# Two-layer graph network on one core: VectorE's one-hot compares set one at a time between its steps on PSUM

## The chip, the core and the metric

The kernel is one program on one NeuronCore of a Trainium2 chip. Its time is the device time of an execution in microseconds (us); lower is better. Of the core's engines, TensorE (PE in the profile; PEld its weight loads) multiplies matrices, VectorE (DVE), ScalarE (ACT) and GpSimd (POOL) do the rest, SyncE (SP) issues transfers. Each engine works through its own queue strictly in order and waits on semaphores where another engine's result is needed. Results of TensorE land in PSUM, all other on-chip data is in SBUF.

## What is computed

The inputs are 12,500 nodes of 64 features, 400,000 edges sorted by their target `dst`, and 32 features per edge.

```python
# layer 0
x_t = leaky_relu(x @ W1n + b1n, 0.1) @ W2n + b2n
e_t = leaky_relu(edge_attr @ W1e + b1e, 0.1) @ W2e + b2e
agg = segment_sum(x_t[src] * e_t * dp_scale, dst)
h   = layernorm(x + agg * res_w) * gamma + beta
x   = layernorm(x + h)
# layer 1: two hops with normalised degrees, self loops added
for _ in range(2):
    h = segment_sum(edge_weight[:, None] * h[col], row)
out = layernorm(x + h @ W.T + b)
```

## The kernel before

The edges are taken in 125 groups of 3,200: 25 tiles of 128 edges. A group runs in four steps, s = 0 to 3, of 8, 8, 8 and 1 tiles. The first 5.5 ms are these groups; the rest is the two hops of layer 1, which multiply a dense matrix of edge counts (98 blocks of 128 nodes square) with node rows.

In each group two jobs run side by side.

**The messages of layer 0.** For step s, TensorE makes the hidden layer (`layer1`, line 837) in a PSUM bank, ScalarE writes its sloped copy (`make_slope`, 652), VectorE takes the maximum with it (`leaky`, 1145, reads PSUM), and TensorE makes the edge vectors (`layer2`, lines 850 and 856, with a short 860 for step 3). VectorE multiplies them in PSUM by the gathered node rows (`message`, 1156). The product is then cut into three bf16 parts, alternating between ScalarE and VectorE: ScalarE copies the high part (`make_high`, 657), VectorE subtracts it (`make_rest`, 1161), ScalarE copies the middle part (`make_mid`, 661), VectorE writes the low part (`make_low`, 1166). Hidden layers are made two steps ahead. `sum_by_node` (line 425) multiplies the parts of a group with one-hot marks (`mark_and_add`, 377 to 409) and sums them by node, once for each block of nodes that the group visits; this is done at the start of the next group. The node rows come by 25 indirect transfers per group that GpSimd issues (`gather_nodes`, 573), with one more for the indices (`gather_tiles`, 581).

**The edge counts for layer 1.** Each group also makes one block of 128 rows of the count matrix, in eight batches, j = 0 to 7, of 16 rows. For a batch VectorE writes two one-hot tensors by comparing an iota with digits of the edges' source nodes: the high digit into `HOH` (128x1568 bf16), the low digit into `LOH` (128x2048 bf16), both on line 1189 and both with all operands in SBUF. TensorE multiplies them (`count_rows`, 869) in four parts of four matmuls, alternating between the two banks of `compared`, and ScalarE copies each part out (`copy_counts`, 670). `HOH` and `LOH` hold two batches, so the compares of batch j must wait until batch j - 2 has been counted:

```python
if j >= 2:
    e.wait_ge(s_vb, bank_use(g, j - 2, V // VB - 1) + 1)
```

Below, H0 and L0 are the high and the low compare of batch 0, and so on; sixteen compares a group. The order of every engine is written out by hand. TensorE's, within a group: `layer2` of steps 0 and 1; counts 6 and 7 of the group before; the sum of the group before; `layer1` of steps 2 and 3; counts 0 and 1; `layer2` of steps 2 and 3; counts 2 and 3; two transposes of keys; `layer1` of the next group's steps 0 and 1 (called 4 and 5 below); counts 4 and 5. ScalarE's: the copies of counts 6 and 7 of the group before; high 0 and 1; slopes 2 and 3; copies of count 0; middle 0 and 1; copies of counts 1 and 2; high 2 and 3; copies of count 3; the keys; slopes 4 and 5; copies of count 4; middle 2 and 3; copies of count 5.

Of the kernel before, what the change touches and what calls it, by code (L numbers as in the profile page):

```python
# [5 lines left out]
def gnn_two_layers(nc, x, x_t, src, dst, src_t, dst_t, edge_attr, W1n, b1n, W2n, b2n, W1e, b1e, W2e, b2e,  # L6
                   res_w, dp_scale, gamma, beta, W, b, out):
    f32, i32, bf16, u8 = mybir.dt.float32, mybir.dt.int32, mybir.dt.bfloat16, mybir.dt.uint8
    ALU, ACT, AX = mybir.AluOpType, mybir.ActivationFunctionType, mybir.AxisListType

    P = 128
# [9 lines left out]
    B = -(-N // P)  # L21
# [24 lines left out]
    V = 16  # L46
# [10 lines left out]
    with ctx:  # L57
        def sb(name, shape, dt=f32):
            return ctx.enter_context(nc.sbuf_tensor(name, shape, dt))

        def sem(name):
            return ctx.enter_context(nc.semaphore(name))
# [39 lines left out]
        def place_in_arena(words):  # L102
            at[0] += words
            return arena[:, at[0] - words:at[0]]
# [4 lines left out]
        pairs = place_in_arena(2 * 2 * P).bitcast(bf16).rearrange("p (q c v t) -> p q c v t", q=2, c=2, t=2)  # L109
# [16 lines left out]
        HOH = U_flat[:, 0:V * P].bitcast(bf16).rearrange("p (q v e) -> p q v e", q=2, e=P)  # L126
        LOH = U_flat[:, V * P:2 * V * P].bitcast(bf16).rearrange("p (q v e) -> p q v e", q=2, e=P)
# [13 lines left out]
        iota_b = sb("iota_b", [P, P], bf16)  # L141
        iota_share = sb("iota_share", [P, P], bf16)
# [111 lines left out]
        s_oh = sem("digits_of_batch_marked")  # L254
# [32 lines left out]
        def step(g, s):  # L287
            return g * S + s

        def through(n):  # L290
            return n + (1 + BIAS)
# [7 lines left out]
        def ahead(g, q, s):  # L299
            if s < S:  # L300
                return g, q, s
            return None if isinstance(g, int) and g == G - 1 else (g + 1, 1 - q, s - S)

        def messages_of(s):
            return edge_out(s)[:, 0:W_OF[s] * D].rearrange("p (k f) -> p k f", f=D)

        def tiles(s):
            return slice(Q * s, Q * s + W_OF[s])
# [10 lines left out]
        def group_before(i, g, q):  # L319
            return None if isinstance(g, int) and g == 0 else (g - 1, 1 - q)  # L320


        def builds(g):
            return not isinstance(g, int) or 0 < g < G - 1

        def leaves(g):
            return not isinstance(g, int) or g > 1

        def turns(g):
            return not isinstance(g, int) or g < G - 1  # L330

        def bank_use(g, j, c):
            return g * USES - USES + 2 + (j * (V // VB) + (2 if j >= 4 else 0) + c)
# [36 lines left out]
        def mark_and_add(e, regs, g, q, which, ids, table, width):  # L370
            seen, last_blk, last_row, last_g = regs
            lo, hi = block_range(e, g, which)
            with e.Fori(lo, hi + 1) as blk:
                n = e.snap(seen)
                blk = a_block(blk)
                e.wait_ge(s_marks[S - 1], n + 1)
                nc.vector.scalar_tensor_tensor(out=window[:, :], in0=iota_b[:, :], scalar=first_place[:, bass.ds(g, 1)],
                                               in1=iota_share[:, :], op0=ALU.is_lt, op1=ALU.add)
                nc.vector.tensor_scalar(local[:, q, :, :],
                                        ids[:, bass.ds(g * K, K)].unsqueeze(2).to_broadcast([P, K, 2]),  # L380
                                        block0[:, bass.ds(blk, 1)], 1.0 / P, ALU.subtract, ALU.mult)\
                    .then_inc(s_local, 1)
                add_last(e, n, last_blk, last_row, last_g, table, width)
                e.wait_ge(s_local, n + 1)
                for s in range(S):
                    e.wait_ge(s_used[s], n + 1)
                    w = W_OF[s]
                    nc.vector.tensor_tensor(  # L388
                        OH[:, tiles(s), :].rearrange("p k (e t) -> p k e t", t=2),
                        window[:, :].rearrange("p (e t) -> p e t", t=2).unsqueeze(1).to_broadcast([P, w, P // 2, 2]),  # L390
                        local[:, q, tiles(s), :].unsqueeze(2).to_broadcast([P, w, P // 2, 2]),
                        ALU.is_equal).then_inc(s_marks[s], 1)
                e.reg_mov(last_row, q)
                e.reg_mov(last_blk, blk)
                e.reg_mov(last_g, g)
                e.reg_add(seen, seen, 1)
# [608 lines left out]
        def _(e):  # L1005
# [100 lines left out]
            for n in range(7):  # L1106
                d, now, to = 1 << n, 1 + n % 2, 2 - n % 2
# [33 lines left out]
            def leaky(g, s):  # L1141
                parts, cols = (P, 4 * P) if W_OF[s] == Q else (D, P)
                e.wait_ge(s_eb, through(step(g, s)))
                e.wait_ge(s_l2, through(step(g, s) - 2))
                nc.vector.scalar_tensor_tensor(  # L1145
                    out=hidden_sb[0:parts, s % 2, 0:cols], in0=hidden(s)[0:parts, 0:cols], scalar=b1e_c[0:parts, :],
                    in1=sloped[0:parts, s % 2, 0:cols], op0=ALU.add, op1=ALU.max).then_inc(s_lk, 1)
# [4 lines left out]
            def message(i, g, q, s):  # L1152
                w = W_OF[s]
                e.wait_ge(s_l2, through(step(g, s)))
                e.wait_ge(s_rows[q][s], (i + 1) * (16 * w))
                nc.vector.tensor_tensor(messages_of(s), messages_of(s), rows[:, q, tiles(s), :], ALU.mult)\
                    .then_inc(s_msg, 1)

            def make_rest(g, q, s):
                e.wait_ge(s_high, through(step(g, s)))  # L1160
                nc.vector.tensor_tensor(messages_of(s), messages_of(s), parts_2[:, q, tiles(s), 0, 0:D], ALU.subtract)\
                    .then_inc(s_rest, 1)

            def make_low(g, q, s):
                e.wait_ge(s_mid, through(step(g, s)))
                nc.vector.tensor_tensor(parts_2[:, q, tiles(s), 2, 0:D], messages_of(s), parts_2[:, q, tiles(s), 1, 0:D],
                                        ALU.subtract).then_inc(s_low, 1)

            def leaky_ahead(g, q, s):
                if (t := ahead(g, q, s)) is not None:  # L1170
                    leaky(t[0], t[2])
# [4 lines left out]
                                               in1=trow[:, q, P:P + P // 2].bitcast(bf16),  # L1176
                                               op0=ALU.not_equal, op1=ALU.add).then_inc(s_key, 1)

            def mark_digits(g, q, j):
                if not builds(g):  # L1180
                    return
                if j == 0:
                    e.wait_ge(s_pair, g * 1)
                if j >= 2:
                    e.wait_ge(s_vb, bank_use(g, j - 2, V // VB - 1) + 1)
                elif leaves(g):
                    e.wait_ge(s_vb, bank_use(g - 1, j + BATCHES_OF - 2, V // VB - 1) + 1)
                for c, (to, iota, w) in enumerate(((HOH, iota_share, B), (LOH, iota_b, P))):
                    ins = nc.vector.tensor_tensor(  # L1189
                        to[:, j % 2, :, 0:w].rearrange("p v (e t) -> p v e t", t=2),  # L1190
                        iota[:, 0:w].rearrange("p (e t) -> p e t", t=2).unsqueeze(1).to_broadcast([P, V, w // 2, 2]),
                        pairs[:, 1 - q, c, V * j:V * (j + 1), :].unsqueeze(2).to_broadcast([P, V, w // 2, 2]),
                        ALU.is_equal)
                ins.then_inc(s_oh, 1)

            def group_work(i, g, q):
                if (t := group_before(i, g, q)) is not None:
                    mark_and_add(e, regs, *t, 0, dst_i, tab, D + 1)
                for s in (0, 2):
                    message(i, g, q, s)  # L1200
                    message(i, g, q, s + 1)
                    mark_digits(g, q, 2 * s)
                    make_rest(g, q, s)
                    make_rest(g, q, s + 1)
                    leaky_ahead(g, q, s + 2)
                    leaky_ahead(g, q, s + 3)
                    mark_digits(g, q, 2 * s + 1)
                    make_low(g, q, s)
                    make_low(g, q, s + 1)
                    mark_digits(g, q, 2 * s + 2)  # L1210
                    if s == 0 and turns(g):
                        make_key(i, g, q)
                    mark_digits(g, q, 2 * s + 3)
            over_groups(e, group_work, apart=1)
            mark_and_add(e, regs, G - 1, 0, 0, dst_i, tab, D + 1)

# [190 lines left out]
```

## Time and profile before

| | us |
|---|---|
| median of three runs | 7788.01 (7785.67 to 7794.85) |
| the profiled execution's own time | 7779.99 |
| its span in the trace | 7778.2 |
| TensorE busy | 6382.4 |
| VectorE busy | 4906.1 |
| ScalarE busy | 4392.0 |
| GpSimd busy | 3990.8 |

A timeline row gives the start in us from the span's start, the duration, the engine, the line and the tensors, the number of instructions merged into it, and in brackets how long the engine had been idle before it and who ended that. Consecutive VectorE instructions overlap a little in the records, so the distance from start to start is what an instruction costs in a queue that never runs dry. The granted TensorE clock (PEclk) is 1.00 at 2.4 GHz and 0.50 at 1.2 GHz.

### The profile page before, as it was taken

Reading aid. Unit: us, or ns where it says so; the run is one execution under the profiler, and the core shown is the slowest. Engines: PE = TensorE matmul, PEld = TensorE weight load, DVE = VectorE, ACT = ScalarE, POOL = GpSimd, SP = SyncE. Lnnn points to the kernel's source line nnn. Section 1 sums busy time; section 2 is a strip of 40 time slices with the busy share of each in tenths; the row PEclk is TensorE's granted clock in tenths of the full one; section 3 lists DMA queues with packets and bytes.
Section 4 is the critical chain, followed back from the end, with each engine's and each line's share of the span. In section 5 each row is a group of like instructions: output and inputs, shape, how many; then the busy total and the mean of one; then the engine's idle time right before and its main releaser. Section 6 shows DMA issues by size and latency. Waiting matters only on the chain.

```text
span 7778.2 us, 153799 instructions
## 1 busy us (share of the span) xinstructions
PE 6382.4 (82%) x51112; PEld 5089.6 (65%) x51113; DVE 4906.1 (63%) x6884; ACT 4392.0 (56%) x6632; POOL 3990.8 (51%) x3315
## 2 busy tenths in 40 slices
PE   7677777777777777777777777777389999999998
PEld 4455555555555555555555555555389999999998
DVE  3666766676667666767667767677745454555554
ACT  1455555555555555555555555555257767666665
POOL 0788888888888888888766666665010000100000
PEclk9666666666666666667777767777699999999999
DMA  3344344334433443343433433433266666666665
GB/s 113 66 76 71 71 76 76 70 72 76 76 70 72 76 76 70 72 76 66 75 65 64 74 64 64 71 67 58 70 182 197 191 192 198 201 182 187 187 190 160
DMA packets 1979707, 809.65 MB, mean 104 GB/s; under 512 B 1680075, under 2 KB 1906563, under 8 KB 1978995
## 3 DMA queue, kind: packets, MB, share of 16 engines
q1 hardware_dynamic: 1845056, 677.46, 38.1%
q0 software_dynamic: 107552, 121.32, 7.3%
q10 hardware_dynamic: 27018, 9.90, 0.5%
q8 instruction: 36, 0.59, 0.0%
q14 instruction: 45, 0.37, 0.0%
HBM read 590.00 MB, written 218.34 MB: 104 GB/s over the span
## 4 chain that ended last, share of the span: by engine, by line
PE 65%; ACT 13%; DVE 11%; issue 8%; DMA 1%; POOL 1%; ACTq 0%; DVEq 0%; SPq 0%; POOLq 0%
PE bank L934 14%; PE compared L869 10%; PE bank L856 9%; ACT arena L670 8%; PE sums L425 7%; PE compared L934 7%; DVE U L1189 7%; PE bank L837 6%; PE sums L934 3%; PE bank L850 3%; ACT U L652 3%; DVE U L1145 1%; PE bank L860 1%; ACT H L657 1%; DMA arena<-counts 1%
## 5 line engine op out<-in xcount | busy, mean ns | idle before, releaser
L573 POOL DMA_INDIRECT arena<-node_rows,arena x3125 | 3799.8, 1216 | 1444.8 <-issue 941.6
L670 ACT ACTIVATE arena<-compared 98x512 uint8<-98x512 f32 x3936 | 2139.3, 594 | 1267.5 <-PE compared L869 1256.1
L869 PE MATMUL compared<-U 128*128 128x128 bf16 x15744 | 1781.1, 265 | 917.3 <-ACT arena L670 468.4
L869 PEld LDWEIGHTS compared<-U 128*128 128x128 bf16 x15744 | 1189.5, 117 | 1507.8 <-ACT arena L670 1327.2
L738 ACT ACTIVATE arena<-arena 128x1792 bf16<-128x1792 uint8 x868 | 1470.2, 1697 | 702.3 <-DMA arena<-counts 365.3
L1278 DVE CAST arena<-arena 128x1792 bf16<-128x1792 uint8 x868 | 947.2, 1094 | 994.5 <-PE sums L934 629.8
L934 PE MATMUL bank<-arena 128*128 x13888 | 1446.8, 248 | 0.0
L1189 DVE TENSOR_TENSOR U<-iota_b,arena 128x2048 bf16<-128x2048 bf16 x984 | 1194.1, 1213 | 0.0
L934 PEld LDWEIGHTS bank<-arena 128*128 128x128 bf16 x13888 | 1186.7, 99 | 2.2
L934 PE MATMUL compared<-arena 128*128 x6944 | 1150.2, 248 | 41.4 <-DMA arena<-hop_parts,first_dst 25.6
L1189 DVE TENSOR_TENSOR U<-iota_share,arena 128x1568 bf16<-128x1568 bf16 x984 | 950.0, 965 | 241.9 <-PE compared L869 241.9
L1145 DVE SCALAR_TENSOR_TENSOR U<-bank,b1e_c,U 128x512 f32<-128x512 f32 x500 | 312.7, 646 | 940.2 <-ACT U L652 937.9
L856 PE MATMUL bank<-w2e,U 128*128 128x128 f32 x3000 | 771.8, 438 | 0.0
L856 PEld LDWEIGHTS bank<-w2e,U 128*128 128x128 f32 x3000 | 663.9, 326 | 160.9 <-issue 160.9
L652 ACT ACTIVATE U<-bank,b1e_slope 128x512 f32<-128x512 f32 x500 | 288.5, 603 | 788.4 <-PE bank L837 737.4
L600 POOL DMA_INDIRECT arena<-hop_parts,first_dst x50 | 60.9, 1218 | 1291.5 <-DMA hop_parts<-arena 1276.8
L934 PEld LDWEIGHTS compared<-arena 128*128 128x128 bf16 x6944 | 627.9, 98 | 53.8 <-issue 52.0
L837 PE MATMUL bank<-arena,w1e 128*128 128x256 f32 x1500 | 611.1, 570 | 10.0 <-DVEq L1137 10.0
L425 PE MATMUL sums<-H,arena 128*128 128x198 bf16 x4275 | 596.4, 320 | 17.0 <-DVE arena L388 17.0
L934 PE MATMUL sums<-arena 128*128 x3472 | 573.8, 247 | 0.0
L425 PEld LDWEIGHTS sums<-H,arena 128*128 128x128 bf16 x4275 | 514.9, 127 | 71.5 <-DVE arena L388 24.7
L837 PEld LDWEIGHTS bank<-arena,w1e 128*128 128x128 f32 x1500 | 407.8, 289 | 108.9 <-DVEq L1137 10.2
(193 smaller groups left out, 3905.6 us busy)
## 6 DMA issues: line engine op xcount, KB each, us to landing
arena<-counts SPq DMA_DIRECT2D x1736, 224.0 KB, 2.6
counts<-arena SPq DMA_DIRECT2D x124, 1568.0 KB, 6.9
arena<-in_edge_attr SPq DMA_DIRECT2D x125, 448.0 KB, 9.6
arena<-node_rows,arena POOLq DMA_INDIRECT x3125, 2.5
hop_parts<-arena ACTq DMA_DIRECT2D x14, 672.0 KB, 5.0
arena<-in_x_t SPq DMA_DIRECT2D x13, 256.0 KB, 2.7
node_rows<-H SPq DMA_DIRECT2D x1, 3136.0 KB, 16.5
edge_rows<-arena SPq DMA_DIRECT2D x1, 3125.0 KB
```

The costliest lines, as they stand in the source:

```text
L425: mm = nc.tensor.matmul(sums[:, q, 0:3 * PW], OH[:, k, :], parts[:, k, :, :].rearrange("p t f -> p (t f)"), start=False, stop=False)
L573: e.indirect_dma_start(out=rows[:, q, k, :], out_offset=None, in_=node_rows, in_offset=bass.IndirectOffsetOnAxis(ap=src_i[:, t:t + 1], axi ...
L652: nc.scalar.activation(sloped[0:parts, s % 2, 0:cols], hidden(s)[0:parts, 0:cols], ACT.Identity, bias=b1e_slope[0:parts, :], scale=SLOPE). ...
L670: nc.scalar.activation(stage[0:B, k, v:v + VB, :].rearrange("p v n -> p (v n)"), compared[0:B, c % 2, :], ACT.Copy).then_inc(s_ev, 1)
L738: nc.scalar.activation(ring[:, a, :, :], raw[:, a, :, :], ACT.Copy).then_inc(s_conv[a], 1)
L837: mm = nc.tensor.matmul(o[:, h * 2 * P:(h + 1) * 2 * P], w1e[:, h, :], ea[:, q, 2 * s:2 * s + 2, :].rearrange("p s e -> p (s e)"), start=T ...
L856: mm = nc.tensor.matmul(o[:, to:to + 2 * D], hidden_sb[:, s % 2, of:of + P], w2e[:, :, :].rearrange("p t f -> p (t f)"), start=False, stop ...
L869: mm = nc.tensor.matmul(compared[:, c % 2, n * P:(n + 1) * P], HOH[:, j % 2, VB * c + n, :], LOH[:, j % 2, VB * c + n, :], start=True, sto ...
L934: mm = nc.tensor.matmul(o, ring[:, a, b, :], moving, start=False, stop=False)
L1145: nc.vector.scalar_tensor_tensor(out=hidden_sb[0:parts, s % 2, 0:cols], in0=hidden(s)[0:parts, 0:cols], scalar=b1e_c[0:parts, :], in1=slop ...
L1189: ins = nc.vector.tensor_tensor(to[:, j % 2, :, 0:w].rearrange("p v (e t) -> p v e t", t=2), iota[:, 0:w].rearrange("p (e t) -> p e t", t= ...
L1278: nc.vector.tensor_copy(ring[:, a, :, :], raw[:, a, :, :]).then_inc(s_conv[a], 1)
```

## The change

`mark_digits` is split into `mark_high` (the waits and the H compare) and `mark_low` (the L compare, which signals that the batch is marked). The sixteen compares themselves are unchanged; only VectorE's order is. Where both compares of a batch, or of two batches, stood together behind a pair of PSUM steps, one compare now stands after each PSUM step. The wait of batch j comes with H, and so ahead of the PSUM step that follows it.

```diff
-            def mark_digits(g, q, j):
+            def mark_high(g, q, j):
                 if not builds(g):
                     return
...
-                for c, (to, iota, w) in enumerate(((HOH, iota_share, B), (LOH, iota_b, P))):
-                    ins = nc.vector.tensor_tensor(
...
-                ins.then_inc(s_oh, 1)
+                mark_digit(q, j, 0, HOH, iota_share, B)
+
+            def mark_low(g, q, j):
+                if builds(g):
+                    mark_digit(q, j, 1, LOH, iota_b, P).then_inc(s_oh, 1)
+
+            def mark_digit(q, j, c, to, iota, w):
+                return nc.vector.tensor_tensor(
...
                 for s in (0, 2):
                     message(i, g, q, s)
+                    mark_high(g, q, 2 * s)
                     message(i, g, q, s + 1)
-                    mark_digits(g, q, 2 * s)
+                    mark_low(g, q, 2 * s)
                     make_rest(g, q, s)
+                    mark_high(g, q, 2 * s + 1)
                     make_rest(g, q, s + 1)
+                    mark_low(g, q, 2 * s + 1)
                     leaky_ahead(g, q, s + 2)
+                    mark_high(g, q, 2 * s + 2)
                     leaky_ahead(g, q, s + 3)
-                    mark_digits(g, q, 2 * s + 1)
+                    mark_low(g, q, 2 * s + 2)
                     make_low(g, q, s)
+                    mark_high(g, q, 2 * s + 3)
                     make_low(g, q, s + 1)
-                    mark_digits(g, q, 2 * s + 2)
                     if s == 0 and turns(g):
                         make_key(i, g, q)
-                    mark_digits(g, q, 2 * s + 3)
+                    mark_low(g, q, 2 * s + 3)
```

VectorE's order in the two halves of a group (msg = `message`, lk = `leaky`):

```
before, first half:  msg0 msg1 H0 L0 rest0 rest1 lk2 lk3 H1 L1 low0 low1 H2 L2 key H3 L3
after,  first half:  msg0 H0 msg1 L0 rest0 H1 rest1 L1 lk2 H2 lk3 L2 low0 H3 low1 key L3
before, second half: msg2 msg3 H4 L4 rest2 rest3 lk4 lk5 H5 L5 low2 low3 H6 L6 H7 L7
after,  second half: msg2 H4 msg3 L4 rest2 H5 rest3 L5 lk4 H6 lk5 L6 low2 H7 low3 L7
```

## Rows read from the trace of the kernel before

**Rows 1.** The page: busy time of each engine; shares of the chain that ended last.
```profile
PE 6382.4 (82%) x51112; PEld 5089.6 (65%) x51113; DVE 4906.1 (63%) x6884; ACT 4392.0 (56%) x6632; POOL 3990.8 (51%) x3315
...
PE 65%; ACT 13%; DVE 11%; issue 8%; DMA 1%; POOL 1%; ACTq 0%; DVEq 0%; SPq 0%; POOLq 0%
```

**Rows 2.** Windows: stretch, length, VectorE's instructions of line 1175, then of line 404.
```profile
300.00:3400.00 3100.00, 25.24 (x75) 0.67 0.41 74
3400.00:5430.00 2030.00, 15.50 (x46) 0.72 0.38 68
...
3400.00:5430.00 2030.00, 31.51 (x89) 0.72 0.38 68
```

**Rows 3.** Waits from 800 to 3400 us: total us, times, longest.
```profile
DVE U L1145 <- ACT U L652: 579.6, 190, 4.5
POOL arena L573 <- issue: 483.9, 1588, 0.3
...
PE compared L869 <- DVE U L1189: 196.3, 126, 1.6
DVE U L1189 <- PE compared L869: 142.2, 127, 1.8
```

**Rows 4.** VectorE's timeline in one group that visits one block.
```profile
3069.26 1.00 DVE L1145 SCALAR_TENSOR_TENSOR U<-bank,b1e_c,U 128x512 f32<-128x512 f32 x2 [4.51 <-ACT U L652]
3070.18 0.96 DVE L1189 TENSOR_TENSOR U<-iota_share,arena 128x1568 bf16<-128x1568 bf16 x1
3071.07 1.21 DVE L1189 TENSOR_TENSOR U<-iota_b,arena 128x2048 bf16<-128x2048 bf16 x1
3072.20 1.27 DVE L1166 TENSOR_TENSOR H<-bank,H 128x512 bf16<-128x512 f32 x2
...
3080.26 0.98 DVE L1189 TENSOR_TENSOR U<-iota_share,arena 128x1568 bf16<-128x1568 bf16 x1 [1.74 <-PE compared L869]
...
3088.51 0.75 DVE L1145 SCALAR_TENSOR_TENSOR U<-bank,b1e_c,U 128x512 f32<-128x512 f32 x1 [0.80 <-ACT U L652]
```

**Rows 5.** TensorE's timeline in the same group.
```profile
3063.30 3.96 PE L425 MATMUL sums<-H,arena 128*128 128x198 bf16 x25
...
3070.01 0.88 PE L869 MATMUL compared<-U 128*128 128x128 bf16 x8 [0.60 <-ACT arena L670]
...
3073.49 1.09 PE L869 MATMUL compared<-U 128*128 128x128 bf16 x8 [0.47 <-ACT arena L670]
3074.52 0.60 PE L850 MATMUL bank<-b2e,ones_b 3*128 3x512 bf16 x1
...
3088.93 0.88 PE L869 MATMUL compared<-U 128*128 128x128 bf16 x8 [0.90 <-ACT arena L670]
...
3093.73 0.60 PE L850 MATMUL bank<-b2e,ones_b 3*128 3x512 bf16 x1
```

**Rows 6.** ScalarE's timeline in the same group.
```profile
3071.42 1.08 ACT L661 ACTIVATE H<-bank 128x512 bf16<-128x512 f32 x2
...
3080.76 0.70 ACT L657 ACTIVATE H<-bank 128x512 bf16<-128x512 f32 x2
```

**Rows 7.** GpSimd: lines from 800 to 3400 us; one gather of the group's timeline.
```profile
L573 POOL DMA_INDIRECT arena<-node_rows,arena x1588 | 2036.9, 1283 | 483.9 <-issue 483.9
...
3073.40 5.20 POOL L573 DMA_INDIRECT arena<-node_rows,arena  x1 [0.30 <-issue]
```

**Rows 8.** Timeline of a group that visits two blocks.
```profile
4413.49 2.34 PE L425 MATMUL sums<-H,arena 128*128 128x198 bf16 x25
...
4423.73 1.00 DVE L1145 SCALAR_TENSOR_TENSOR U<-bank,b1e_c,U 128x512 f32<-128x512 f32 x2
...
4428.78 0.60 PE L850 MATMUL bank<-b2e,ones_b 3*128 3x512 bf16 x1
```

**Rows 9.** Windows: engines' busy time, then PEclk, DMA share, GB/s.
```profile
3063.50:3066.70 3.20, 3.20 (x22) 2.91 (x21) 1.25 (x2) 0.41 (x1) 2.59 (x3) 0.50 0.77 124
...
4408.30:4418.40 10.10, 6.66 (x70) 4.87 (x70) 3.69 (x11) 4.33 (x8) 7.72 (x8) 1.00 0.45 74
```

More of the change, by code:

```diff
@@ L1187, in mark_digits @@
                     e.wait_ge(s_vb, bank_use(g - 1, j + BATCHES_OF - 2, V // VB - 1) + 1)
-                for c, (to, iota, w) in enumerate(((HOH, iota_share, B), (LOH, iota_b, P))):
-                    ins = nc.vector.tensor_tensor(
[L1190 to L1193, printed above, removed]
-                ins.then_inc(s_oh, 1)
+                mark_digit(q, j, 0, HOH, iota_share, B)
[4 more added lines that the diff above has]
+                return nc.vector.tensor_tensor(
+                    to[:, j % 2, :, 0:w].rearrange("p v (e t) -> p v e t", t=2),
+                    iota[:, 0:w].rearrange("p (e t) -> p e t", t=2).unsqueeze(1).to_broadcast([P, V, w // 2, 2]),
+                    pairs[:, 1 - q, c, V * j:V * (j + 1), :].unsqueeze(2).to_broadcast([P, V, w // 2, 2]),
+                    ALU.is_equal)
             def group_work(i, g, q):
```

## The prediction

> **What bounds the kernel now.** I read the page first, for which engine carries the time. TensorE is busy for 82% of the span and is 65% of the chain that ended last; VectorE is 63% busy and 11% of the chain [rows 1]. Only the groups are touched by the change, so next I sized them. Line 1175 runs once a group: 75 times in the first 3100 us, or 41.3 us a group, and 46 times in the next 2030 us, or 44.1 us a group; in that second stretch line 404, which runs once a visit, counts 89, so these groups mostly visit two blocks [rows 2]. The steady one-visit groups repeat within about 0.1 us of 41.0. I take 78 groups of the first kind and 45 of the second.
>
> The waits of the steady stretch from 800 to 3400 us (some 63 groups) say where an edit of VectorE's order can count. TensorE waits for a compare 126 times, 196.3 us in all: twice a group, 1.56 us each [rows 3]. These are the two spots where VectorE reaches H1/L1 and H5/L5 late, after the leaky pair, while TensorE has finished counts 0 and 4. That is the stall the change can remove. In the other direction H waits for a count 127 times, 142.2 us, and leaky waits for ScalarE for 579.6 us: VectorE has idle time ahead of the leaky pair into which compares can move [rows 3].
>
> **What an alternation costs by itself.** Starts in an unbroken queue: H costs 3071.07 - 3070.18 = 0.89, L costs 3072.20 - 3071.07 = 1.13, a 512-column PSUM step 0.60 to 0.67 (half of 1.27; leaky 0.75 less the overlap), the short step of 64 columns about 0.25 (leaky pair 3069.26 to 3070.18 is 0.92, less 0.67) [rows 4]. The step from SBUF to PSUM at 3072.20 shows the same overlap of about 0.08 as the one from H to L, so I charge nothing for switching. If that cover were gone, sixteen switches at 0.08 would be 1.3 us of VectorE's time a group, of which only those between the waits below would be on the path. The number of instructions is the same.
>
> **First half of a one-visit group.** *Removed:* the 1.56 us wait of count 1. H1 and L1 now run around rest1, in the 4.51 us idle before leaky 2 [rows 4], so count 1 can start when count 0 ends at 3070.01 + 0.88 = 3070.89 [rows 5]. It does not gain 1.56: its last two parts need ScalarE's copies of its first two, and ScalarE must do the middle pair first, 3071.42 to 3072.50 [rows 6]. Then one copy of 0.59 (an estimate from the pace of such copies), so the last two parts start at about 3073.05 instead of 3073.49, and `layer2` of step 2 at about 3074.08 instead of 3074.52 [rows 5]. Gain 0.44.
> *Added:* a new wait ahead of leaky 3 and all behind it. H2 needs count 0: leaky 2 ends at about 3069.95, H2 starts at 3070.93. Then H2 0.89, leaky 3 0.25, L2 1.13, low0 0.68: low0 is done at 3073.88. `layer2` of step 2 needs it at 3074.08. It fits, with 0.2 to spare. H3 then waits for count 1 and low1 stands behind it, done near 3075.6, but `layer2` of step 3 wants it only 2.5 us after step 2.
> *Moved:* msg3 goes behind H4, and H4 waits for count 2 (it started at 3080.26 [rows 4], just as count 2 ended). msg3 is now over at 3080.26 + 0.90 + 0.21 = 3081.37, with about 0.06 for the signal 3081.43. ScalarE's high 3 started at 3080.76 + 0.49 = 3081.25 [rows 6], so it and the copies of count 3 behind it, which TensorE waits for, are late by 0.18. GpSimd also waits for msg3 before it reuses the rows, but the rows that it then fetches are wanted two groups on. Net gain of the half: 0.44 - 0.18 = 0.26.
>
> **Second half.** *Removed:* the wait of count 5. *Added:* H6 waits for count 4, over at 3088.93 + 0.88 = 3089.81 [rows 5], and leaky 5, which ran at 3088.51 [rows 4], stands behind it. The chain is H6 at 3089.85, leaky 5 at 3090.74, L6 at 3091.41, low2 at 3092.54, done 3093.2. Count 5 itself could be over by about 3092.6, so low2 is what `layer2` of step 0 waits for: about 3093.25 instead of 3093.73 [rows 5]. Gain 0.48. H7 and low3 behind it end by 3094.3 and are wanted at 3095.8.
> So a one-visit group gains 0.26 + 0.48 = 0.74 us, and 78 of them 58 us.
>
> **Two-visit groups.** Here the second sum holds VectorE back, and from msg0 to the leaky pair it has no idle time: leaky 2 starts at 4423.73 without a wait worth the name [rows 8]. Before low0 ends it now has H2 and L2 to do as well, 2.02 us. By the same sums low0 would be done at about 4429.15, and `layer2` of step 2, which began at 4428.78 [rows 8], begins at 4429.17: a loss of 0.39 where the other groups gain 0.44. With 0.18 for msg3 and the 0.48 of the second half: a loss of 0.09, 4 us over 45 groups.
>
> **The sum.** 58 - 4 = 54 us. The profiled execution took 7779.99 us, 1.8 outside its span of 7778.2, and lies 8 us below the median of 7788.01. 7780 - 54 = 7726 for a profiled one, 7734 for the median: 0.7% faster. Nothing behind the groups is touched.
>
> **GpSimd.** From 800 to 3400 us it never waits for a semaphore: 1588 gathers at 1.283 busy and 0.30 of issue, one behind another [rows 7, 3], which with the index gathers fills the whole stretch. But it is slowed by the compares: most gathers take about 0.94, and one in each group takes 5.20, from 3073.40, when H2 starts, through L2, the key, H3 and L3 until msg2 reads PSUM [rows 7]. Others take up to 2.2. The excess over 0.94 is 0.34 x 25 = 8.5 us a group. With a PSUM step behind every compare no gather can be held longer than a compare, so I expect 3 to 6 us and a GpSimd that gets ahead and then waits.
> The Trainium skill, "SBUF — State Buffer", says that GpSimd and VectorE share a pair of ports under an exclusive lock, and that the loser is fully blocked until the VectorE instruction is over; the row of 5.20 agrees that a gather is blocked whole, and goes further, for five VectorE instructions pass. By this rule the change serves the gathers. That changes my sum only if gathers pace the groups, and no engine in the rows waits for them.
>
> **Rivals.**
> 1. *The clock takes the gain back.* TensorE's 25 matmuls of a sum take 3.96 us in the one-visit group [rows 5], at a granted clock of 0.50 (1.2 GHz), and 2.34 us in the two-visit group [rows 8], at 1.00 (2.4 GHz) [rows 9]. The groups repeat to 0.1 us with the clock's pattern fixed to the work. If the work starts earlier against the clock's changes, a stretch now at 2.4 GHz may fall to 1.2. It needs to cost only 0.7 of a group's 41 us to leave nothing. Time 7788. For it: how exactly the groups repeat. Against: the dearest pieces run at 1.2 GHz already.
> 2. *The clock adds to the gain.* The sum moves into a stretch at 2.4 GHz: another 1.6 us in 78 groups, 126 us, 7608.
> 3. *Gathers paced the groups after all.* Then up to 3 us a group comes free, 78 x 3 = 234: about 7550. Against it: no wait for a gather.
> 4. *Slower: low0 and low2 come late everywhere.* In one-visit groups low0 has 0.2 us to spare and low2 sets `layer2` already. If the switches cost 0.08 each or count 0 ends later, the H wait ahead of the leaky steps decides: as soon as low0 is 0.7 late and low2 0.5 late, the gain is gone. With the two-visit loss of 0.57 in the first half of all 123 groups and nothing won in the second, 70 us are lost: 7858.
> 5. *Nothing moves*, since TensorE's stall turns into an equal wait for ScalarE's copies or for low: within the same numbers as the first rival, and counted with it.
>
> **Chances.** My forecast 0.45 (7734); clock takes it back, or stall replaced one for one, 0.28 (7788); clock adds 0.09; gathers 0.03; slower 0.15. No change means within 0.2% of 7788, 16 us, about what can be told from no change here. Faster 0.57, same 0.27, slower 0.16. Alone, the forecast has 7700 to 7765, from 0.35 to 1.1 us a one-visit group. The range has to reach over the unchanged time and a small loss, and toward the clock's gift: 7640 to 7800.
>
> **What would show it.** After: TensorE's waits for L1189 gone from the one-visit stretch, or a tenth; in their place waits of line 850 for L1166, about 0.4 to 0.7 once a group, and the two-visit groups with one more. VectorE's waits for a count rise, now at H2, H6 and H4, and its wait for ScalarE ahead of leaky 2 shrinks by about 2 us. One-visit groups at 40.2 us. The gathers' mean below 1.2, no more 5.2, and waits of GpSimd for line 1156 in the first stretch. Wrong if the groups keep 41.0 with other clock levels on the sum and `layer1`, or if line 850 starts later than 3074.5 did against the count before it.

## The result and the profile after

The changed kernel takes 7498.82 us (median of 8 runs, 7494.73 to 7501.93) against 7793.54 us (8 runs, 7785.67 to 7802.85): a ratio of 0.9622 with a 95% interval of 0.9611 to 0.9632. I had forecast 7734 with a range of 7640 to 7800. The sign was right; the gain is 295 us where I had 54, and the time lies outside the range.

The page of the changed kernel, beside [rows 1]: busy time of each engine, then the shares of the chain.

```profile
PE 6073.2 (81%) x51112; PEld 4813.0 (64%) x51113; DVE 4924.8 (66%) x6884; ACT 4383.5 (58%) x6632; POOL 3739.3 (50%) x3315
...
PE 55%; DVE 14%; ACT 14%; issue 12%; DMA 3%; POOL 1%; ACTq 1%; DVEq 0%; SPq 0%; POOLq 0%
```

The same instructions ran. VectorE's busy time is the same to 0.4%, so single compares cost nothing by themselves; TensorE's is 309 us less, and nothing was taken from TensorE. Its work ran faster.

Where the time came from, by windows of the changed kernel that count line 1175 (once a group), as in [rows 2]:

```profile
300.00:3150.00 2850.00, 27.34 (x76) 0.77 0.45 80
3150.00:5140.00 1990.00, 14.93 (x45) 0.76 0.38 68
```

The granted clock of the first stretch rose from 0.67 to 0.77. A count in a window is off by up to one group at its ends, so the starts of the key's instruction say more: the 1st, the 79th and the last (124th), before and after.

```profile
215.21 0.35 DVE L1175 SCALAR_TENSOR_TENSOR key<-arena,row_dst 128x128 bf16<-128x128 f32 x1 [8.52 <-DMA arena<-edge_rows,row_tile]
...
3403.11 0.33 DVE L1175 SCALAR_TENSOR_TENSOR key<-arena,row_dst 128x128 bf16<-128x128 f32 x1
...
5419.86 0.33 DVE L1175 SCALAR_TENSOR_TENSOR key<-arena,row_dst 128x128 bf16<-128x128 f32 x1
```

```profile
214.99 0.35 DVE L1175 SCALAR_TENSOR_TENSOR key<-arena,row_dst 128x128 bf16<-128x128 f32 x1 [8.46 <-DMA arena<-edge_rows,row_tile]
...
3143.19 0.35 DVE L1175 SCALAR_TENSOR_TENSOR key<-arena,row_dst 128x128 bf16<-128x128 f32 x1 [1.77 <-DMA arena<-edge_rows,row_tile]
...
5130.73 0.33 DVE L1175 SCALAR_TENSOR_TENSOR key<-arena,row_dst 128x128 bf16<-128x128 f32 x1
```

The first 78 groups, nearly all one-visit, went from 40.9 to 37.5 us each and gave 260 us. The other 45, nearly all two-visit, went from 44.8 to 44.2 us each and gave 29 us. The spans differ by 283 us, so most of the gain came from one kind of group, but the two-visit groups gained as well.

Now TensorE's timeline in one such group of the changed kernel, with the start of the next sum, beside [rows 5]:

```profile
2004.18 2.34 PE L425 MATMUL sums<-H,arena 128*128 128x198 bf16 x25
...
2009.28 0.88 PE L869 MATMUL compared<-U 128*128 128x128 bf16 x8 [0.60 <-ACT arena L670]
...
2012.32 1.10 PE L869 MATMUL compared<-U 128*128 128x128 bf16 x8 [1.07 <-ACT arena L670]
2013.34 0.60 PE L850 MATMUL bank<-b2e,ones_b 3*128 3x512 bf16 x1
...
2027.97 0.89 PE L869 MATMUL compared<-U 128*128 128x128 bf16 x8 [0.90 <-ACT arena L670]
...
2032.40 0.37 PE L850 MATMUL bank<-b2e,ones_b 3*128 3x512 bf16 x1 [0.89 <-DVE H L1166]
2032.71 1.67 PE L856 MATMUL bank<-w2e,U 128*128 128x128 f32 x8
...
2036.66 0.61 PE L869 MATMUL compared<-U 128*128 128x128 bf16 x8
...
2041.75 2.34 PE L425 MATMUL sums<-H,arena 128*128 128x198 bf16 x25
```

And from the kernel before, the stretch that follows [rows 5]:

```profile
3094.26 2.08 PE L856 MATMUL bank<-w2e,U 128*128 128x128 f32 x8
...
3098.67 1.06 PE L869 MATMUL compared<-U 128*128 128x128 bf16 x8
...
3104.16 2.17 PE L425 MATMUL sums<-H,arena 128*128 128x198 bf16 x13
```

(The last row shows only the 13 of 25 matmuls that fell into its window.) In us, cut at the same instructions, a group compares like this; a row of eight matmuls of line 869 is two of a count's four parts:

| from, to | before | after | change | forecast |
|---|---|---|---|---|
| start of the sum to the last two parts of count 0 | 6.71 | 5.10 | -1.61 | 0 |
| to `layer2` of step 2 | 4.51 | 4.06 | -0.45 | -0.44 |
| to the last two parts of count 4 | 14.41 | 14.63 | +0.22 | +0.18 |
| to `layer2` of the next step 0 | 4.80 | 4.43 | -0.37 | -0.48 |
| to the next sum | 10.43 | 9.35 | -1.08 | 0 |
| sum | 40.86 | 37.57 | -3.29 | -0.74 |

The three stretches that the change reorders came out within 0.11 us of the forecast. The other 2.7 us lie in the two stretches for which I had forecast nothing. The sum of 25 matmuls takes 2.34 us instead of 3.96, `layer2` of step 0 1.67 instead of 2.08, and count 6 begins with 0.61 us for eight matmuls instead of 1.06. That is the clock, as the windows of the changed kernel show (columns as in [rows 9]):

```profile
2004.20:2006.50 2.30, 2.30 (x27) 2.14 (x26) 2.19 (x4) 0.57 (x2) 1.69 (x3) 1.00 0.65 106
...
2036.80:2050.30 13.50, 9.52 (x94) 6.38 (x91) 10.84 (x16) 10.24 (x20) 10.76 (x10) 1.00 0.63 99
2050.50:2064.00 13.50, 11.98 (x58) 8.41 (x57) 9.50 (x14) 7.30 (x15) 10.76 (x10) 0.50 0.52 106
```

The sum now runs at 1.00 (2.4 GHz), where it ran at 0.50 in [rows 9]. The engine is at 2.4 GHz from count 6 through the sum to the first parts of count 1 without a break.

The waits from 800 to 3000 us of the changed kernel (59 groups), beside [rows 3]:

```profile
DVE U L1195 <- PE compared L869: 236.2, 343, 2.2
DVE U L1145 <- ACT U L652: 142.6, 117, 1.6
DVE key L1175 <- DMA arena<-edge_rows,row_tile: 104.4, 59, 1.9
...
PE bank L850 <- DVE H L1166: 49.0, 58, 0.9
```

TensorE no longer waits for a compare; it waits once a group, 0.84 us, for low2. VectorE waits 4.0 us a group for counts instead of 2.3, and 2.4 for ScalarE ahead of the leaky steps instead of 9.2. One wait is new: 1.77 us in every group for the index gather ahead of the key. GpSimd's gathers:

```profile
L573 POOL DMA_INDIRECT arena<-node_rows,arena x1465 | 1681.3, 1148 | 446.4 <-issue 446.4
```

Their mean fell from 1.283 to 1.148 us, an excess over 0.94 of 5.1 us a group instead of 8.5, but GpSimd still never waits for the message: the group became shorter by 3.4 us too.

### The profile page after: what moved, and what is told of

Same layout as the page of the kernel before. It is cut to its first block, busy times and chain, and to the rows that moved or that the text cites. A ratio compares the mean times of both kernels' runs of the same rounds, so it can differ in the third digit from the quotient of the medians.

```text
span 7495.5 us, 153799 instructions
## 1 busy us (share of the span) xinstructions
PE 6073.2 (81%) x51112; PEld 4813.0 (64%) x51113; DVE 4924.8 (66%) x6884; ACT 4383.5 (58%) x6632; POOL 3739.3 (50%) x3315
## 4 chain that ended last, share of the span: by engine, by line
PE 55%; DVE 14%; ACT 14%; issue 12%; DMA 3%; POOL 1%; ACTq 1%; DVEq 0%; SPq 0%; POOLq 0%
PE bank L934 13%; ACT arena L670 11%; PE bank L856 9%; PE compared L934 7%; PE compared L869 6%; PE bank L837 5%; DVE U L1195 5%; PE sums L425 4%; PE sums L934 3%; PE bank L850 3%; DMA arena<-counts 2%; DVE U L1145 2%; DVE H L1166 1%; DVE bank L1156 1%; ACT arena L738 1%
## 5 line engine op out<-in xcount | busy, mean ns | idle before, releaser
L573 POOL DMA_INDIRECT arena<-node_rows,arena x3125 | 3550.1, 1136 | 1411.0 <-issue 939.7
L869 PE MATMUL compared<-U 128*128 128x128 bf16 x15744 | 1663.3, 246 | 801.5 <-ACT arena L670 685.2
L869 PEld LDWEIGHTS compared<-U 128*128 128x128 bf16 x15744 | 1067.1, 109 | 1406.4 <-ACT arena L670 1261.8
L856 PE MATMUL bank<-w2e,U 128*128 128x128 f32 x3000 | 720.1, 416 | 0.0
L856 PEld LDWEIGHTS bank<-w2e,U 128*128 128x128 f32 x3000 | 615.7, 304 | 142.0 <-issue 142.0
L425 PE MATMUL sums<-H,arena 128*128 128x198 bf16 x4275 | 466.4, 272 | 16.9 <-DVE arena L388 16.9
L657 ACT ACTIVATE H<-bank 128x512 bf16<-128x512 f32 x500 | 242.3, 503 | 391.4 <-DVE bank L1156 383.4
```

Of the source, the lines that this page charges most:

```text
L425: mm = nc.tensor.matmul(sums[:, q, 0:3 * PW], OH[:, k, :], parts[:, k, :, :].rearrange("p t f -> p (t f)"), start=False, stop=False)
L573: e.indirect_dma_start(out=rows[:, q, k, :], out_offset=None, in_=node_rows, in_offset=bass.IndirectOffsetOnAxis(ap=src_i[:, t:t + 1], axi ...
L856: mm = nc.tensor.matmul(o[:, to:to + 2 * D], hidden_sb[:, s % 2, of:of + P], w2e[:, :, :].rearrange("p t f -> p (t f)"), start=False, stop ...
L869: mm = nc.tensor.matmul(compared[:, c % 2, n * P:(n + 1) * P], HOH[:, j % 2, VB * c + n, :], LOH[:, j % 2, VB * c + n, :], start=True, sto ...
```

## The experiments

A group's length below is that of one-visit groups, from the count of the key's line in the stretch from 300 to 3100 us, with the granted clock of that stretch. Total is the median. Ratios are to the kernel before on the same chip. The runs of e9 lie 1.3% apart (7325 to 7418 us), and its trace is of the fastest.

| kernel | total, us | ratio (95%) | us a group | PEclk |
|---|---|---|---|---|
| before | 7793.54 | 1 | 41.2 (68) | 0.67 |
| after | 7498.82 | 0.9622 (0.9611 to 0.9632) | 37.8 (74) | 0.77 |
| e1 pairs ahead | 7427.68 | 0.9522 (0.9505 to 0.9539) | 37.3 (75) | 0.74 |
| e2 single, late | 7555.96 | 0.9691 (0.9674 to 0.9709) | 37.8 (74) | 0.75 |
| e3 before, fewer gathers | 7792.58 | one run | 41.2 (68) | 0.67 |
| e4 after, fewer gathers | 7493.97 | one run | 37.8 (74) | 0.77 |
| e5 before, filled | 7515.23 | 0.9641 (0.9618 to 0.9663) | 39.4 (71) | 0.83 |
| e6 after, 6 zeros a sum | 7632.7 | 0.979 (0.9771 to 0.981) | 39.4 (71) | 0.72 |
| e7 after, 16 zeros a sum | 7812.6 | 1.0026 (1.0014 to 1.0039) | 39.4 (71) | 0.74 |
| e8 before, 6 zeros a sum | 7879.4 | 1.0107 (1.0087 to 1.0127) | 40.6 (69) | 0.69 |
| e9 after, filled | 7393.15 | 0.9501 (0.9481 to 0.9521) | 37.3 (75) | 0.84 |
| e10 pairs ahead, filled | 7195.86 | 0.9234 (0.9219 to 0.925) | 36.8 (76) | 0.87 |
| e11 first half only | 7714.62 | 0.9909 (0.989 to 0.9927) | 39.4 (71) | 0.70 |
| e12 second half only | 7649.97 | 0.9813 (0.9795 to 0.9832) | 40.0 (70) | 0.72 |
| e13 before, filled, fewer gathers | 7183.68 | 0.9214 (0.9159 to 0.9268) | 35.0 (80) | 0.89 |
| e14 after, filled, fewer gathers | 7287.88 | 0.9347 (0.9298 to 0.9397) | 35.9 (78) | 0.86 |
| e15 pairs, filled, fewer gathers | 6998.92 | 0.8977 (0.8938 to 0.9015) | 34.6 (81) | 0.90 |

### e1: the stall removed, the pairs kept

Against VectorE's order of before:

```diff
                     make_rest(g, q, s + 1)
+                    mark_high(g, q, 2 * s + 1)
+                    mark_low(g, q, 2 * s + 1)
                     leaky_ahead(g, q, s + 2)
                     leaky_ahead(g, q, s + 3)
-                    mark_digits(g, q, 2 * s + 1)
```

> The sixteen compares stay in pairs (H then L at once); only H1 L1 and H5 L5 go ahead of the leaky pair, so that no count waits for a compare. The long hold of a gather over H2 L2 key H3 L3 stays possible. Stall and clock theory: TensorE's two stalls of 1.56 us a group go, the work meets the clock otherwise, and the groups that visit one block fall from 41.0 us to 37.5 to 39 us, total 7500 to 7620. Gather theory (single compares matter because gathers are held less): groups stay near 41, total above 7740. By sums of waits alone (0.7 us a group): about 7730.

7427.68 us: more than the change itself wins, with the compares in pairs. Spreading them one by one is not what made the kernel faster. From 800 to 3200 us TensorE waits for a compare once, for 0.3 us in all, and VectorE's own waits are these:

```profile
DVE U L1195 <- PE compared L869: 83.9, 64, 1.4
DVE U L1145 <- ACT U L652: 219.9, 187, 2.3
```

H's waits for a count, 4.0 us a group in the changed kernel, are 1.3 here: H2, H4 and H6 stand later in the queue, behind both PSUM steps of their pair.

### e2: single compares, the stall kept

Against the changed kernel:

```diff
                     make_rest(g, q, s)
-                    mark_high(g, q, 2 * s + 1)
                     make_rest(g, q, s + 1)
-                    mark_low(g, q, 2 * s + 1)
                     leaky_ahead(g, q, s + 2)
-                    mark_high(g, q, 2 * s + 2)
+                    mark_high(g, q, 2 * s + 1)
                     leaky_ahead(g, q, s + 3)
-                    mark_low(g, q, 2 * s + 2)
+                    mark_low(g, q, 2 * s + 1)
```

(H2 then stands behind low0, L2 behind low1, H3 and L3 behind the key.)

> The compares are spread one by one between steps on PSUM, but H1 and H5 stay behind the first leaky step, as before the change, so counts 1 and 5 still wait for a compare by about 1.5 us or more. Gather theory: most of the gain stays, groups of 38 us, about 7550. Stall and clock theory: the groups stay at 41 us or within 0.7 us of it, 7730 to 7850.

7555.96 us, against what I expected of the stall. Its rows from 800 to 3000 us:

```profile
PE compared L869 <- DVE U L1195: 147.3, 117, 1.5
...
L425 PE MATMUL sums<-H,arena 128*128 128x198 bf16 x1475 | 138.2, 249 | 0.0
```

TensorE still waits twice a group for a compare, 1.26 us each, and yet the groups take 37.8 us instead of 41.2. The matmuls of the sum take 249 ns each, as in the changed kernel, where before they took 350. So the stall was not the price of the slow group, and its removal not the condition of the fast one. The total stays 57 us above the changed kernel's because the two-visit groups have a mean of 45.5 us here. By its time alone this run would have spoken for the gathers; the next two speak against them.

### e3 and e4: fewer gathers

```diff
-                for k in range(K):
+                for k in range(K if g < 2 else 2 * Q):
...
-                e.wait_ge(s_rows[q][s], (i + 1) * (16 * w))
+                e.wait_ge(s_rows[q][s], (i + 1) * (16 * w) if s < 2 else 16 * w)
```

> VectorE's order of before; from group 2 on only the 16 gathers of steps 0 and 1 are made, and steps 2 and 3 multiply by the rows of groups 0 and 1, so layer 0's sums are not the reference's. Gather theory (gathers paced the groups): one-visit groups fall well below 41.0 us, total under 7600. Stall and clock theory: nothing waited for a gather, so the groups stay at 41.0 us and the total within 0.3% of before.

> The changed kernel with the same nine gathers a group left out (layer 0's sums are not the reference's). In its trace VectorE waits 1.74 us a group for the index gather ahead of the key. If gathers pace it now, the one-visit groups fall below 37.5 us, by up to 1.7 us each, to about 7370. If the clock and the chain through TensorE hold it at 37.5 us, the wait ahead of the key goes and the total stays within 0.3% of 7499.

With 9 of 25 gathers a group gone, the kernel before takes 7792.58 us and the changed one 7493.97, one run of each: nothing on either side. In e3 GpSimd now waits for the message for 1044.4 us of the 2400 from 800 to 3200:

```profile
POOL arena L573 <- DVE bank L1156: 1044.4, 59, 17.8
```

In e4 the 1.77 us ahead of the key are gone and the one-visit group is as long as it was. With all its gathers GpSimd never waited for the message in that stretch of either kernel, and paced neither.

### e5: the clock alone

The order of before. TensorE gets useless work in its two stalls:

```diff
+            def fill(q):
+                for _ in range(12):
+                    nc.tensor.matmul(sums[:, q, 256:256 + P], ident_b[:, :], ident_b[:, :], start=True, stop=True)
...
                     count_rows(g, q, 0)
+                    fill(q)
                     count_rows(g, q, 1)
```

(and the same between counts 4 and 5)

> VectorE's order of before. TensorE does twelve more matmuls of 128 columns, whose result nothing reads, behind count 0 and again behind count 4, where it idled for 1.56 us for a compare (at 2.4 GHz about 0.9 us of work, at 1.2 GHz about 1.4). Theory of the stall: nothing is won, the groups stay at 41.0 us, 7790 or a little over. Clock theory: more work in the same time can only raise the granted clock of later stretches; if that moves a sum to 2.4 GHz the one-visit groups fall below 41.0, by up to 3.4 us, total 7500 to 7750, with more work than before.

7515.23 us: the ratio of 0.9641 is nearly that of the change, from 24 more matmuls a group on the busiest engine and VectorE's order untouched. That the two numbers are so close is chance, for the gain is spread otherwise: 133 us in the first 78 groups and 128 in the other 45, where the change gave 260 and 29. TensorE's timeline in one of its groups:

```profile
2003.96 0.83 PE L892 MATMUL sums<-ident_b 128*128 128x128 bf16 x12
2005.65 0.62 PE L869 MATMUL compared<-U 128*128 128x128 bf16 x8 [0.85 <-DVE U L1195]
...
2007.86 1.16 PE L856 MATMUL bank<-w2e,U 128*128 128x128 f32 x8
...
2016.40 1.03 PE L869 MATMUL compared<-U 128*128 128x128 bf16 x8 [4.98 <-DVE U L1195]
...
2038.84 2.34 PE L425 MATMUL sums<-H,arena 128*128 128x198 bf16 x25
```

The fill fits into the stall (0.85 us of it are left). `layer2` behind it takes 1.16 us instead of 2.08, and the sum 2.34 (over all groups its matmuls have a mean of 285 ns, so not every sum is fast). The mean granted clock is 0.83. This is the experiment that shows the clock as a lever of its own. It also shows what comes next: the 4.98 us in the middle are TensorE behind VectorE behind GpSimd. VectorE's timeline of the same stretch:

```profile
2007.52 1.21 DVE L1195 TENSOR_TENSOR U<-iota_b,arena 128x2048 bf16<-128x2048 bf16 x1
2013.89 0.35 DVE L1181 SCALAR_TENSOR_TENSOR key<-arena,row_dst 128x128 bf16<-128x128 f32 x1 [5.16 <-DMA arena<-edge_rows,row_tile]
```

The key waits for its index gather, and H3 and L3 are queued behind it.

### e6, e7, e8: more work in the sum

```diff
                     if s == S - 1:
+                        for _ in range(6):
+                            nc.tensor.matmul(sums[:, q, 0:3 * PW], ones_b[0:1, :], zeros_b[:, 0:3 * PW],
+                                             start=False, stop=False)
```

(16 instead of 6 in e7; e8 is e6's edit in the kernel before)

> The changed kernel with six more matmuls of zeros (198 columns, one row) in each sum, some 0.094 us each at 2.4 GHz: 0.56 us of work on TensorE's path, 96 us over 171 visits if times add up, 7595. If the clock's changes set the length of a group, the one-visit groups stay at 37.5 us and the total within 0.4% of 7499.

> As the last one with sixteen matmuls of zeros a sum: 1.5 us at 2.4 GHz, 2.6 us at 1.2 GHz. If times add up: 7499 + 171 x 1.5 = 7755. If the clock's changes set a group's length: either 37.5 us still (under 7530) or a jump of the one-visit groups back to about 41 us (7770), nothing in between.

> The kernel before with six more matmuls of zeros a sum, at 1.2 GHz in one-visit groups, 0.16 us each. If times add up: 1.0 us in 78 groups and about 1.5 us in 45 groups, 7930. If the clock's changes set a group's length: one-visit groups stay at 41.0 us, total within 0.5% of 7793.

None of the three went as either expectation had it. The starts of the key in e6, of three groups in a row and then of two in a row among the two-visit ones:

```profile
1933.82 0.34 DVE L1178 SCALAR_TENSOR_TENSOR key<-arena,row_dst 128x128 bf16<-128x128 f32 x1
1971.51 0.34 DVE L1178 SCALAR_TENSOR_TENSOR key<-arena,row_dst 128x128 bf16<-128x128 f32 x1
2012.33 0.34 DVE L1178 SCALAR_TENSOR_TENSOR key<-arena,row_dst 128x128 bf16<-128x128 f32 x1
...
4418.44 0.34 DVE L1178 SCALAR_TENSOR_TENSOR key<-arena,row_dst 128x128 bf16<-128x128 f32 x1
4462.80 0.34 DVE L1178 SCALAR_TENSOR_TENSOR key<-arena,row_dst 128x128 bf16<-128x128 f32 x1
```

Half a microsecond of work made every second one-visit group 40.8 us instead of 37.7, a mean of 39.2, or 1.7 us more than in the changed kernel: three times what was added. Two-visit groups, where twice the work was added, stayed at 44.4 us. In e7, with ten more of these matmuls, the one-visit groups still have a mean of 39.3 (39.9 and 38.6 in turn), at no further cost, while its two-visit groups rose to 48. In e8 the one-visit groups even fell, from 41.2 to 40.6 by the table, with more work in each; its two-visit groups went from 44.8 to about 48, and the total rose by 1.1%. In e6 more work went with a lower granted clock, 0.72 against 0.77, so the premise of e5's expectation, that more work can only raise it, does not hold here. Small amounts of TensorE work don't add up here: they change nothing, or cost a multiple, or give time back, by which stretches are granted which clock.

### e9 and e10: the clock and the order together

> The changed kernel with the twelve matmuls that nothing reads behind count 0 and behind count 4. They may now cost up to 1 us each where they stand in the way. Clock theory: TensorE stays at 2.4 GHz for more of a group, the one-visit groups fall below 37.5 us unless the gathers pace them (they need about 37 us with single compares); total 7300 to 7480. If the clock has nothing more to give: 7499 to 7650.

> The order of pairs set ahead of the leaky steps, with the same filling matmuls. Clock theory: below 7428, about 7250 to 7400. Gather theory in its weaker form (gathers pace only once TensorE is fast, and pairs hold them longer): VectorE waits for the index gather ahead of the key and the groups are no shorter than in the filled kernel with single compares.

Both carry e5's fill. e9 takes 7393.15 us, about 1.5% less than e5: of the 3.8% that the change gave without the fill, that much is left with it. e10 takes 7195.86 us, 7.7% below the kernel before, and is the fastest that computes everything; without the fill its order took 7427.68. In both, the one-visit groups stop near 37 us, and VectorE waits for the index gather ahead of the key. In e10, 800 to 3000 us:

```profile
DVE key L1181 <- DMA arena<-edge_rows,row_tile: 175.7, 60, 3.9
...
L573 POOL DMA_INDIRECT arena<-node_rows,arena x1501 | 1668.0, 1111 | 457.6 <-issue 457.6
```

25 gathers at 1.111 + 0.30 and one for the indices at about 1.25 make 36.5 us, next to 36.7 from key to key. Here gathers pace the groups, which e15 confirms. The two-visit groups gained most: 39.2 us each instead of 44.8.

### e11 and e12: one half at a time

`for s in (0, 2)` is split in two, one with the new order and one with the old.

> The new order in the first half of a group (steps 0 and 1) only. By the sums of waits: 0.26 us won in one-visit groups and 0.57 lost in two-visit groups, total within 0.2% of before. Clock theory: the sum stays at 1.2 GHz or not, so a one-visit group of 41.0 us or a jump to about 37.5 to 39; no small step.

> The new order in the second half (steps 2 and 3) only. By the sums of waits: 0.48 us won in each of 123 groups, 59 us, 7735. Clock theory: this half sets when count 5, layer2 and the sum of the next group start, so it is the likelier one to carry the jump to about 37.5 us: near 7500 to 7550.

The halves give 0.9909 and 0.9813, which multiply to 0.972; together they give 0.9622. Neither makes the small step of the sums of waits, and neither the whole jump: the matmuls of the sum have means of 299 and 274 ns, between 350 and 249. I had put the jump into the second half; that was wrong, it needs both.

### e13 to e15: filled, with fewer gathers

e5, e9 and e10 with the edit of e3.

> Order of before, filling matmuls, and nine gathers a group left out from group 2 on (layer 0's sums are not the reference's). If gathers pace the filled kernel (39.2 us a group, with waits of up to 6.4 us for the index gather), it falls below 38 us and 7515 falls to about 7400. If not, nothing changes.

> The changed kernel, filled, without the nine gathers (layer 0's sums are not the reference's). If gathers pace it at 37.25 us it falls to 36 us or less and 7393 to about 7300. With all three orders free of gathers, what is left between them is the orders' own: by the sums of waits 0.7 us a group between before and after.

> Pairs ahead of the leaky steps, filled, without the nine gathers (layer 0's sums are not the reference's). If gathers pace it at 36.7 us, it falls to 35 us or less, 7196 to about 7080; shorter than with single compares, since low0 and low2 don't stand behind a wait for a count.

The order of before falls from 7515 to 7184 us, so gathers held it in e5. And with fewer gathers and the fill the ranking turns round: the kernel before takes 7184, the changed one 7288, 1.4% more (two runs of each). The clock is not the same in the two, though: 0.89 and 0.86 from 300 to 3100 us, 0.82 and 0.79 from 3100 to 4700. Two one-visit groups whose `layer1`, `layer2` and sum take the same times, from sum to sum, in e13 and then in e14:

```profile
2019.29 2.34 PE L425 MATMUL sums<-H,arena 128*128 128x198 bf16 x25
...
2053.54 2.34 PE L425 MATMUL sums<-H,arena 128*128 128x198 bf16 x25
```

```profile
2027.10 2.34 PE L425 MATMUL sums<-H,arena 128*128 128x198 bf16 x25
...
2061.56 2.34 PE L425 MATMUL sums<-H,arena 128*128 128x198 bf16 x25
```

These are 34.25 and 34.46 us: the changed order costs some 0.2 us of a group here. The mean difference is 0.7 us (34.87 and 35.58 from key to key in the first 78 groups); in the rest of it the clock differs too, and these runs don't part the two. TensorE's waits for VectorE from 800 to 3000 us, in e13 for compares, in e14 for low2 (0.7 to 0.9 us) and low1 (0.20), in nearly every group:

```profile
PE compared L869 <- DVE U L1195: 111.8, 126, 1.0
```

```profile
PE bank L850 <- DVE H L1172: 64.5, 124, 0.9
```

They are shorter in e14, the slower of the two, so they alone don't explain the 1.4%. The pairs set ahead (e15) have almost none of either, and take 6999 us, although the matmuls of their sums have a mean of 330 ns: the fast clock lies elsewhere in their groups.

## Why the prediction was wrong

**What bounds the kernel: right in part.** The two stalls for H1/L1 and H5/L5 went, and no gather paced the groups. But the stalls were not what made the group long: e2 has them and is as fast.

**Cost of an alternation, nothing: right.** VectorE's busy time rose by 0.4%, and from L2 to low0 it is 1.13 us from start to start in the changed kernel (2011.35 to 2012.48), as before.

**One-visit groups: the steps right, the term too small.** The forecast of 0.74 us was made of -0.44, +0.18 and -0.48; measured -0.45, +0.22 and -0.37, so 0.60 us from what the order does directly. The step that failed is the sum "a one-visit group gains 0.26 + 0.48 = 0.74 us": every TensorE instruction in it kept the duration it had in the trace before, that is, its clock. Measured, the group gained 3.3 to 3.4 us, and 2.7 of them in the sum (1.6) and from `layer2` of step 0 to the next sum (1.1), because the sum, the beginning of that `layer2` and the beginning of count 6 run at 2.4 GHz instead of 1.2. I had the sum's part as rival 2, with 0.09 and 1.6 us a group, and gave the opposite rival, that the clock takes the gain back, 0.28. The argument "the dearest pieces run at 1.2 GHz already" spoke for rival 2 and against rival 1, and I used it only for a mild discount. Rivals 1 and 5, by which nothing is gained, are refuted by the time. e5 shows the clock giving 280 us to the order of before; e2 shows the fast sum with the stalls in place.

**Two-visit groups: the steps right, the sum again without the clock.** I had forecast a loss of 0.09 us each; they gained 0.65 on the mean. In two of them, with sums at 4413.49 before and at 4403.93 after, the reordered stretches changed by +0.47, +0.05 and -0.49 us where I had +0.39, +0.18 and -0.48, and line 850 waits for low0:

```profile
4419.72 0.58 PE L850 MATMUL bank<-b2e,ones_b 3*128 3x512 bf16 x1 [0.84 <-DVE H L1166]
```

The gain lies outside of them: eight of the 45 groups took 46.7 us or more before, and none takes over 44.7 now. The 44.1 us of [rows 2] was low besides, as a count in a window; from key to key it was 44.8.

**GpSimd.** Shorter holds, right in size (5.1 us a group, forecast 3 to 6; no hold of 5.20). "GpSimd gets ahead and then waits" was wrong: the groups shrank as well, and the index gather comes 1.77 us late for the key. That wait cost nothing (e4). Rival 3, gathers paced the groups: refuted by e3 and e4, for the kernels compared. True in e5, e9 and e10, once TensorE is faster. The Trainium skill's rule on the shared port pair ("SBUF — State Buffer", "Who interferes with whom") is that it is an exclusive lock. The trace agrees for single compares: L2 and H3 at 2011.35 and 2013.45 end at 2012.56 and 2014.43, and the two gathers held beside them end 0.81 us after each, at 2013.37 and 2015.24. What the holds cost was not measured by itself; leaving out nine gathers a group changed nothing in the kernels compared, and 332 us in the filled one (e5 against e13).

**Rival 4, slower because low0 and low2 come late:** low2 comes late in every one-visit group (0.84 us), low0 only in two-visit groups, and neither outweighed the gain. What they cost is not shown by e13 and e14, which differ in the clock too.

**The range** of 7640 to 7800 left out what its own rival 2 had named, a sum of 2.34 us instead of 3.96, and 7608. With the 3.3 us that were measured, which count `layer2` and the counts as well, 78 groups give 7788 - 257 = about 7530; the two-visit groups' 29 us are the rest.

What stays open: why a given order gets the fast clock in a given stretch. Single compares and single late got a fast sum in every group (249 ns a matmul), pairs ahead nearly so (257), useless matmuls in part (285), e11 and e12 in part (299 and 274). I can show that the clock changed, not derive it.

## What to carry to other kernels

Where a loop repeats to 0.1 us and the granted clock inside it goes up and down, price an edit twice: with each TensorE stretch at the clock it has, and with the dearest stretches at the other level. Here 0.6 us of waiting came with 2.7 us of clock. Before crediting an order of instructions with a gain on such a loop, fill the idle spots of TensorE with work that nothing reads in both versions, and compare stretches that run at the same clock; what is left there is the order's. Here the gain fell from 3.8% to about 1.5% with the fill, and turned into a loss once gathers were left out too. And an engine that is never idle for a semaphore may still pace nothing: leave out some of its work and look.

## What was not expected of the hardware

- 24 useless matmuls in a group of 41 us made the kernel before faster by 3.6% (e5), and the order of e1, already 4.8% faster, by a further 3.1% (e10).
- 0.52 us more work on TensorE in the sum cost 1.7 us a one-visit group and 0.1 us a two-visit group with twice that (e6).
- A gather that starts as H2 starts is held for 4.25 us over five VectorE instructions on SBUF, and ends 0.9 us after the next step on PSUM begins [rows 7]; with single compares no gather takes over 2.15 us from 800 to 3000 us of the changed kernel, a hold of 1.21.
